# Attention scores of two head groups, issued alternately in 32-row tiles of TensorE

### What does this kernel compute?

```python
q = Q @ Wq.T + bq;  k = K @ Wk.T + bk;  v = V @ Wv.T + bv     # K = V = ctx, Q = layernorm(x)
q, k, v = (t.reshape(b, s, NUM_HEAD, HID_DIM) for t in (q, k, v))
atten = jnp.einsum('bqhd,bkhd->bhqk', q, k) / np.sqrt(HID_DIM)
atten = jnp.where(mask, jnp.float32(-10000000000.0), atten)
atten = jax.nn.softmax(atten, axis=3)
out = jnp.einsum('bhqk,bkhv->bqhv', atten, v).reshape(b, s, d) @ Wo.T + bo
x = x + jnp.tanh(g_xattn[0]) * out
x = x + jnp.tanh(g_ffn[0]) * top2_of_8_experts(layernorm(x))
```

### Which lines change?

The queries of a block are copied once instead of four times with a mask. Each scores product takes only the 32 partitions of its head group, as a 32-row tile of the array. The scores of two groups are issued together: both causal products, then the six float32r products, alternately one of each group. The wait for the bank is that for the later of the two groups. The scores of groups 0 and 1 stand where those of group 0 stood, and those of groups 2 and 3 where those of group 2 stood.

```diff
-                for x, t, mask, n in ((Kx, KT, nth_mask, HG), (Qx, QT, group_mask, NG)):
-                    m = nc.gpsimd.tensor_tensor(
-                        x[:, p], t[:, :, bass.ds(b * P, P)].unsqueeze(2).to_broadcast([P, 2, n, P]),
-                        mask[:].unsqueeze(1).unsqueeze(3).to_broadcast([P, 2, n, P]), ALU.mult)
-                m.then_inc(kx_ok, 1)
+                nc.gpsimd.tensor_copy(Qx[:, p, :, 0], QT[:, :, bass.ds(b * P, P)])
+                nc.gpsimd.tensor_tensor(Kx[:, p], KT[:, :, bass.ds(b * P, P)].unsqueeze(2).to_broadcast([P, 2, HG, P]),
+                                        nth_mask[:].unsqueeze(1).unsqueeze(3).to_broadcast([P, 2, HG, P]),
+                                        ALU.mult).then_inc(kx_ok, 1)
...
             def scores(b, p, g, first):
...
-                    pe.wait_ge(exp_ok, NG * (b - 1) + g + 1)
-                mm(bank[g][:], ident_b[:], causal[:].rearrange("p h k -> p (h k)"), start=True, stop=False)
+                    pe.wait_ge(exp_ok, NG * (b - 1) + g + 2)
+                pair = (g, g + 1)
+                for h in pair:
+                    mm(bank[h][:], ident_b[:], causal[:].rearrange("p h k -> p (h k)"), start=True, stop=False)
                 for q_part, k_part in ((LEAD, LEAD), (REST, LEAD), (LEAD, REST)):
-                    m = mm(bank[g][:], Qx[:, p, q_part, g], Kx[:, p, k_part].rearrange("p h k -> p (h k)"),
-                           start=False, stop=(k_part == REST))
-                m.then_inc(s_ps, 1)
+                    for h in pair:
+                        rows = slice(32 * h, 32 * h + 32)
+                        m = mm(bank[h][:], Qx[rows, p, q_part, 0], Kx[rows, p, k_part].rearrange("p h k -> p (h k)"),
+                               start=False, stop=(k_part == REST))
+                        if k_part == REST:
+                            m.then_inc(s_ps, 1)
...
                 for g in range(NG):
-                    if "scores" in parts:
+                    if "scores" in parts and g % 2 == 0:
                         scores(i, j % 2, g, "first" in parts)
```

More of the change, by code:

```diff
@@ L146, in flamingo_block @@
         nth_mask = sb("nth_mask", [P, HG])
-        group_mask = sb("group_mask", [P, NG])
         tri8 = sb("tri8", [P, NE, NE])
@@ L403, in _ @@
             own_columns(0, 0, None)
-            pool.wait_ge(mask_ok, 2)
+            pool.wait_ge(mask_ok, 1)
             pool.wait_ge(kx_first, 1)
@@ L632, in _ @@
             nc.vector.tensor_reduce(nth_mask[:], head_mask[:].rearrange("p (g n) -> p n g", n=HG), AX.X, ALU.add).then_inc(mask_ok, 1)
-            nc.vector.tensor_reduce(group_mask[:], head_mask[:].rearrange("p (g n) -> p g n", n=HG), AX.X, ALU.add).then_inc(mask_ok, 1)
             dve.wait_ge(small_in, SMALL)
@@ L809, in _ @@
             dve.wait_ge(rest_ok, 2)
[L810 to L814, removed]
+            dve.wait_ge(mask_ok, 1)
+            nc.vector.tensor_copy(Qx[:, 0, :, 0], QT[:, :, 0:P])
+            nc.vector.tensor_tensor(Kx[:, 0], KT[:, :, 0:P].unsqueeze(2).to_broadcast([P, 2, HG, P]),
+                                    nth_mask[:].unsqueeze(1).unsqueeze(3).to_broadcast([P, 2, HG, P]),
+                                    ALU.mult).then_inc(kx_first, 1)
             dve.wait_ge(const_ok, CONSTS)
```

### Where does the old version spend its time?

One profiled execution on the slowest core, in us unless ns is written; L12 is line 12 of the kernel. 1 busy time (PEld: TensorE's weight loads), 2 busy tenths in 40 slices (PEclk: granted clock), 3 DMA queues, 4 the chain that ended last, 5 costly groups with the idle time before them and its releaser, 6 DMA issues.

```text
span 559.6 us, 14184 instructions
## 1 busy us (share of the span) xinstructions
PE 479.8 (86%) x4566; PEld 382.0 (68%) x4566; DVE 319.3 (57%) x1111; ACT 313.9 (56%) x890; POOL 340.1 (61%) x281
## 2 busy tenths in 40 slices
PE   3888999999999999999999997804997888878880
PEld 3555777777777777777777775704987778768880
DVE  4796455676776767767667676711444444433431
ACT  2778877777777777777777775511332223223320
POOL 4457744444766666657666752370766866867685
PEclk9999999999999999999999999765999999999997
DMA  5258000000100001001000010193444544544543
GB/s 146 80 163 261 1 1 3 20 1 2 39 21 29 21 10 39 11 10 38 20 29 20 10 61 17 44 162 45 72 57 62 64 58 70 64 48 70 66 59 27
DMA packets 43854, 28.29 MB, mean 51 GB/s; under 512 B 4256, under 2 KB 40736, under 8 KB 43824
## 3 DMA queue, kind: packets, MB, share of 16 engines
q0 software_dynamic: 13312, 9.68, 13.2%
q1 hardware_dynamic: 30512, 18.25, 12.9%
HBM read 14.26 MB, written 13.65 MB: 50 GB/s over the span
## 4 chain that ended last, share of the span: by engine, by line
PE 53%; issue 17%; DMA 8%; POOL 7%; ACT 5%; DVE 5%; POOLq 2%; DVEq 0%; SPq 0%; ACTq 0%
PE bank L971 16%; PE bank L992 10%; PE bank L980 10%; DMA out<-probs,ids 6%; PE bank L969 6%; POOL out L441 5%; ACT probsT L520 3%; PE bank L1008 2%; PE bank L1007 2%; DMA records<-record,places 2%; PE bank L1000 1%; POOL records L384 1%; DVE rows_sb L608 1%; PE bank L1010 1%; PE bank L1108 1%
## 5 line engine op out<-in xcount | busy, mean ns | idle before, releaser
L441 POOL DMA_INDIRECT out<-probs,ids x75 | 117.6, 1568 | 57.8 <-issue 41.5
L497 ACT ACTIVATE probs<-bank,nmax 128x128 f32<-128x128 f32 x512 | 148.1, 388 | 0.8 <-DVE nmax L647 0.8
L971 PE MATMUL bank<-Kx,Qx 128*128 128x512 f32 x384 | 133.5, 457 | 0.0
L580 ACT ACTIVATE rows_sb<-bank 128x384 f32<-128x384 f32 x100 | 49.2, 492 | 128.8 <-PE bank L1108 126.6
L520 ACT COPY probsT<-bank 128x512 f32<-128x512 f32 x128 | 76.0, 594 | 69.1 <-PE bank L980 65.7
L647 DVE TENSOR_REDUCE nmax<-bank 128x4 f32<-128x512 f32 x128 | 88.1, 689 | 41.1 <-PE bank L971 39.1
L349 POOL TENSOR_TENSOR Kx<-KT,nth_mask 128x1024 fp32r<-128x1024 f32 x31 | 58.6, 1889 | 83.6 <-PE bank L971 82.3
L384 POOL DMA_INDIRECT records<-record,places x64 | 65.3, 1020 | 48.4 <-DVE places L769 33.4
L1117 PE MATMUL bank<-KT,rows_sb 128*128 128x128 f32 x600 | 75.4, 279 | 8.5 <-DVE probs L905 7.6
L971 PEld LDWEIGHTS bank<-Kx,Qx 128*128 128x128 f32 x384 | 72.9, 190 | 9.7
L1117 PEld LDWEIGHTS bank<-KT,rows_sb 128*128 128x128 f32 x600 | 70.3, 192 | 12.4 <-DVE probs L905 8.9
(11 more groups left out here) (161 smaller groups left out, 639.8 us busy)
## 6 DMA issues: line engine op xcount, KB each, us to landing
w_raw<-records SPq DMA_DIRECT2D x26, 205.5 KB, 2.7
x_all<-in_x SPq DMA_DIRECT2D x8, 256.0 KB, 2.8
rows_sb<-in_ctx SPq DMA_DIRECT2D x8, 256.0 KB, 3.1
down_raw<-in_L_ffn_expert_down SPq DMA_DIRECT2D x1, 2048.0 KB, 16.1
out<-x_all SPq DMA_DIRECT2D x8, 256.0 KB, 2.6
records<-pad_rec SPq DMA_DIRECT2D x8, 205.5 KB, 6.4
out<-probs,ids POOLq DMA_INDIRECT x75, 3.3
records<-record,places POOLq DMA_INDIRECT x64, 2.4
```

Of the source, the lines that this page charges most:

```text
L441: nc.gpsimd.indirect_dma_start(out[:, :], bass.IndirectOffsetOnAxis(ids[:, part:part + 1].bitcast(U32), 0), y[:, part, :], None, compute_o ...
L497: e = nc.scalar.activation(probs[:, p, h], bank[g][:, (h - HG * g) * P:(h - HG * g + 1) * P], ACT.Exp, bias=nmax[:, p, h:h + 1])
L971: m = mm(bank[g][:], Qx[:, p, q_part, g], Kx[:, p, k_part].rearrange("p h k -> p (h k)"), start=False, stop=(k_part == REST))
```

### What were the times without the change?

| | |
|---|---|
| time, median of three runs | 560.94 us (559.74 to 561.61) |
| profiled execution, its own time | 561.37 us |
| its span in the profile | 559.6 us |
| mean granted TensorE clock | 0.963 |
| PE busy | 479.8 us (86%) |
| PE weight load busy | 382.0 us (68%) |
| DVE / ACT / POOL busy | 319.3 / 313.9 / 340.1 us |
| from 100 to 300 us of the span | PE busy 99%, ACT 75%, granted clock 1.00 |

### What was expected?

TensorE was taken to bound the attention loop, with one stretch per step set by ScalarE. Each step changes by 2P - 2.42 us (P: a pair's time), +3 to +9 us over 31 steps: 565 us, between 549 and 590 us.

### Did it help?

Change in run time: +2.5%.

| | before | after |
|---|---|---|
| time, median (lowest to highest) | 560.34 us (559.03 to 561.61) | 574.31 us (573.45 to 575.61) |
| ratio, 95% interval | | 1.0248 (1.0228 to 1.0268) |
| span in the profile | 559.6 us | 571.9 us |
| PE / PE weight load busy | 479.8 / 382.0 us | 459.6 / 335.2 us |
| DVE / ACT / POOL busy | 319.3 / 313.9 / 340.1 us | 349.3 / 310.2 / 293.9 us |

The kernel is 2.5% slower, about 14 us, although TensorE is 20 us less busy.

A forecast was written before the change was run, and what follows sets the result against it.

The forecast's parts named there:

- the scores products overlap in the row tiles: Scores of two groups: six products take three slots, 0.64 to 0.69 us; without overlap, 15%, the kernel takes some 605 us.
- the wait ahead of the first value products: Attention step: two sets of transposes fill 0.97 of 1.28 us through ScalarE's copy, so 0.31 us are waited.
- the fourth group's scores had been free: Third transposes to last value products: ScalarE already sets this stretch, so 0.91 us of scores there cost nothing before.
- the sum: Change of an attention step: (P - 1.82 + 0.31) + (P - 0.91) = 2P - 2.42 us, +0.1 to +0.3 us.
- the size of a pair, P: Time for two groups' scores issued together: 1.25 to 1.35 us instead of 1.82; break-even at 1.21 us.
- The 0.2 us for going into the row mode and back: Cost per pair of scores of entering and leaving the tiled mode, about 0.2 us, taken from the 32-column value products.
- GpSimd's shorter work is off the path: GpSimd's query copy in the attention loop: its being shorter was claimed to be off the path; no size given.

### Why was the prediction right in its direction and short in its size?

The forecast was 565 us in a range of 549 to 590 us, 4 us slower; measured were 574.31 us, 14 us slower (ratio 1.0248). The direction and the range held, but the loss was more than three times the one forecast.

**Main cause.** The change takes the scores of the fourth head group out of a stretch of the step where they cost next to nothing and puts them ahead of it. The stretch runs from the third transposes to the last value products. ScalarE's copy, exponentials, centring pass and copy fill 3.14 us of it without a gap once the third transposes are done, and below that it does not go; it can be longer. Before, it took 3.31 us with one group of scores inside it. After, it takes 3.14 us, TensorE waits 0.75 us at its end, and the pair of 1.41 us stands in front, where 0.91 us stood. With the second pair alone put behind the third transposes, the kernel took 550.87 us, 1.4% faster than the one before (ratio 0.9864), against 2.5% slower as the change has it. That is 3.8%, or about 21 us, from the place of one pair. The two visits to the row mode in a step cost about as much, 0.34 us each or 21 us over 31 steps, but the faster kernel pays them as well.

**Right: the scores products overlap in the row tiles.** This had been left at 85%. Their starts fall two by two, and the spacing inside the mode is 0.23 us as for one product before. With the new order but the full-array products and masked queries of the kernel before, it took 595.85 us, so the row tiles and the shorter copy of the queries win about 22 us against that.

**Right in kind, short in size: the wait ahead of the first value products.** The prediction said that two sets of transposes in a row do not cover ScalarE's copy, and put the loss at 0.31 us, from a transpose-to-use time of 1.28 us less 0.97 us of transposes. The profile shows a wait of 0.31 us there, but the transpose-to-use time is 1.40 us, so the step loses 1.40 - 0.97 = 0.43 us. With the first pair behind the first transposes this wait went and the kernel took 561.32 us (ratio 1.0046).

**Nearly right: the fourth group's scores had been free.** Taking 0.91 us of scores out of the stretch shortened it by 0.17 us; the sum had zero. The reason given, that ScalarE already set this stretch before, was not right: its last copy came 0.25 us later than its own chain allows, right behind the last transposes. The stretch lay just above ScalarE's floor, which is why the scores were nearly free.

**The step that failed: the size of a pair, P.** The sum was 2P - 2.42 us a step. It took P at 1.25 to 1.35 us, though its own terms (0.46, 0.64 to 0.69 and 0.2 us) add up to 1.30 to 1.35 us, which is 6 to 9 us for the kernel; the forecast of 4 us lay below its own sum. The 0.2 us for going into the row mode and back was borrowed from the 32-column tiles of the value products. Part of that price rests on a row misread: the 0.43 us set against the 0.58 us of value products is the busy time of eight of the sixteen, not what all would need without the mode.

Measured is P = 1.41 us. In the trace the pieces are: 0.31 us from the last causal product to the first row-tile products, where 0.22 us is the pace before; 0.34 us from the first row-tile products to the next, where the pace is 0.23 us; 0.32 us from the last to the transposes. Behind that the transposes take 0.59 us instead of 0.53. With row tiles and one group at a time, so that nothing can overlap, one group takes 1.19 us instead of 0.91, and a visit costs 0.34 us; four of them made the step 1.37 us longer. With P = 1.41 us the same sum gives 0.40 us a step and 12 us over 31 steps; the traces show 0.38 us for an ordinary step. That it fits so closely is in part luck: the wait that was 0.12 us short and the 0.17 us of the stretch nearly cancel.

The Trainium skill, page "TensorEngine Tiling (Array Packing)", section Tiling Modes, says that changing the tiling mode drains the engine. These traces are in keeping with it: about 0.1 us is lost on each side of the mode. The extra 0.11 us behind the first products is seen in the trace and not explained here.

**Left out: the start of the loop.** The first two blocks end about 1.6 us late, where one ordinary step loses 0.38 us. About 0.8 us of it is the clock: from 55 to 60 us the granted clock was 0.66, partly the level of 1.2 GHz, and 1.00 in the kernel before. Also, a pair now waits for the later of its two banks (1.73 us for ScalarE's exponentials ahead of block 1, where the single groups before did not wait); what this alone cost was not measured. The prediction had no term for either.

**Right: GpSimd's shorter work is off the path.** Its busy time fell by 46 us. With the same shorter work, row tiles and one group at a time, the step was longer by the four visits of 0.34 us to within 0.01 us, which leaves no gain from GpSimd.

### What carries over to other kernels?

Where engines work in turn, give each piece of TensorE work a place before counting what it costs: inside a stretch that another engine limits it is free until the stretch is full, and ahead of it every microsecond counts. In this kernel 1.41 us of scores cost 0.66 us inside such a stretch and the whole 1.41 us ahead of it. When instructions are paired to share a mode, the pair moves one of the two; try it on the side where the other engine is being waited for. Count a visit to row tiles from a trace of such a visit: here 0.34 us each, so it pays only if more than that overlaps. Here each visit saved three products of 0.23 us, 0.69 us in all, and kept half of that.

### What was not expected?

**VectorE's small operations grew to over 2 us.** Three of its operations that work from SBUF to SBUF are much longer in the changed kernel: in the mean 1.44 us instead of 0.42, 1.86 instead of 0.18 and 1.18 instead of 0.18 us. The first of them is shown (timeline, DVE, and below it POOL, of the same moment; then its group, L738, and that of the same operation, L741, in the kernel before):

```profile
203.08 2.08 DVE L738 TENSOR_TENSOR rank_a<-rank_a,tri 128x256 f32<-128x256 f32 x1
```

```profile
202.99 1.88 POOL L348 TENSOR_TENSOR Kx<-KT,nth_mask 128x1024 fp32r<-128x1024 f32 x1
```

```profile
L738 DVE TENSOR_TENSOR rank_a<-rank_a,tri 128x256 f32<-128x256 f32 x8 | 11.5, 1442 | 0.1
```

```profile
L741 DVE TENSOR_TENSOR rank_a<-rank_a,tri 128x256 f32<-128x256 f32 x8 | 3.3, 418 | 0.1
```

The operation starts while GpSimd lays out the keys and ends 0.29 us after GpSimd does; the new order moved GpSimd's layout to the same moment. Operations that read PSUM ran beside it at their usual length (the maxima, 0.69 us). VectorE is 30 us busier by this. In the changed kernel it costs nothing that the steps show: they are as regular as before. In other orders it does. The same long operations (1.45 us in the mean on L738) stand in the kernel with the second pair of scores behind the third transposes, and five of its steps take about 9.21 us instead of 8.82, with this wait ahead of the first value products:

```profile
180.00 0.43 PE L995 MATMUL bank<-probsT,columns 128*32 128x128 f32 x8 [0.69 <-DVE attnT L653]
```

Together that is some 2 us of its 550.87 us. With the first pair behind the first transposes five steps take about 9.49 us instead of 9.19. With the full-array products in the new order, where GpSimd's layout is two operations of 1.9 us, one VectorE operation took 3.90 us and the first value products then waited 0.89 us for VectorE. The Trainium skill, page "SBUF — State Buffer", section SBUF: two separate sides, says that VectorE and GpSimd share a pair of ports as an exclusive lock, held for the whole instruction, which VectorE takes for operations with two SBUF inputs or in a two-port mode. The operation shown has two inputs in SBUF, and its end right behind GpSimd's agrees with it.

**The clock at the start of the loop.** With row tiles one group at a time the granted clock was 0.50, the level of 1.2 GHz, from 55 to 125 us of the profiled execution, with TensorE busy all the time, and 1.00 in the later stretches with the same work. From 55 to 60 us it was 0.66 in the changed kernel and with its second pair moved, and 0.73 with its first pair moved. In the two kernels without row tiles, the one before and the one with the new order alone, it was 1.00 there. So each kernel with row tiles had a stretch at the lower level at this place and neither of the others did; why, and why it ended, no run here shows.
